# Cutting the scores below the 64th with Relu and a subtraction instead of a VectorE compare, in an attention kernel on eight cores

### What does this kernel compute?

```python
# per image: h = edge filter of the picture, [256 tokens, 256]
dots = einsum('bhid,bhjd->bhij', l2norm(q), l2norm(k)) * 10.0   # 16 heads, 260 keys (4 of memory)
dots = einsum('hg,bgij->bhij', W_pre_th, dots)                  # mix over heads
dots = where(causal, -max, dots)
vk = top_k(dots, 64)[0][..., -1:]                               # the 64th largest score of each row
attn = softmax(where(dots < vk, -max, dots), axis=-1)
attn = einsum('hg,bgij->bhij', W_post_th, attn)                 # mix over heads
out = einsum('bhij,bhjd->bhid', attn, v) * head_scale * sigmoid(x @ Wg + bg)
h = h + out @ Wo
h = h + relu(layernorm(h) @ w1 + b1) @ w2 + b2
```

### What does the change do?

`cut_and_sum` goes. VectorE now writes a bias out of the cut (`give_cut`). ScalarE computes Relu(2^70 * (cut - score)), which is zero for what is kept and huge for what is not; GpSimd subtracts it from the scores (`drop`), and ScalarE then takes the exponential of that and its sum. Rows with few keys, whose cut is found from the low end, are copied out of PSUM with their sign turned, and no longer turned by VectorE. The maximum of rows that are not searched from the top comes from a reduction. Scaling the mixing matrix moves from ScalarE to GpSimd. There are three buffers in place of two for `probs` and `mix_n`; the products of a slot (`pt_ps`) are issued three slots later instead of one, behind the score products of the slot. `values` and `gate_heads` of the image before move to slot 1. The tile `x_in` now lies in `wide`, for room. The loop over the two middle images is written out.

```diff
...
-MASKED = -1e30
+MASKED = -1e16
...
 SCHEDULE = {
-    0: (("prev", "values", 0, 3), ("cur", "softmax"), ("prev", "values", 3, 4), ("prev", "gate_heads", 0, 3),
-        ("prev", "move_h"), ("prev", "gate_heads", 3, 4), ("next", "load_x"), ("cur", "v", 0, 1), ("next", "gray")),
-    1: (("cur", "v", 1, 4), ("cur", "softmax"), ("cur", "keep_h")),
-    2: (("cur", "softmax"), ("cur", "v", 4, 5), ("next", "edges", 0, 1)),
+    0: (("cur", "softmax"), ("next", "load_x"), ("next", "gray")),
+    1: (("prev", "values", 0, 3), ("cur", "softmax"), ("prev", "values", 3, 4), ("prev", "gate_heads", 0, 3),
+        ("prev", "move_h"), ("prev", "gate_heads", 3, 4), ("cur", "v", 0, 2)),
+    2: (("cur", "softmax"), ("cur", "keep_h"), ("cur", "v", 2, 5), ("next", "edges", 0, 1)),
...
 LAST_SCHEDULE = {
-    0: (("prev", "values", 0, 1), ("prev", "gate_heads", 0, 1), ("prev", "values", 1, 2),
-        ("prev", "gate_heads", 1, 2), ("cur", "softmax"), ("prev", "values", 2, 4), ("cur", "v", 0, 1)),
-    1: (("prev", "gate_heads", 2, 3), ("cur", "softmax")),
-    2: (("cur", "softmax"), ("prev", "move_h"), ("prev", "gate_heads", 3, 4)),
+    0: (("cur", "softmax"),),
+    1: (("prev", "values", 0, 4), ("cur", "softmax"), ("prev", "gate_heads", 0, 2), ("cur", "v", 0, 1)),
+    2: (("cur", "softmax"), ("prev", "gate_heads", 2, 3), ("prev", "move_h"), ("prev", "gate_heads", 3, 4)),
...
-    11: (("cur", "gate", 3, 4), ("own", "own_values", 0), ("prev", "xn2_t"), ("prev", "add_b2"), ("cur", "softmax")),
-    12: (("cur", "softmax"), ("own", "own_project", 0)),
-    13: (("own", "own_norm", 0), ("cur", "softmax"), ("prev", "ffn_up", 0, 4), ("prev", "ffn_down", 0, 1)),
-    14: (("cur", "softmax"), ("prev", "ffn_down", 1, 2), ("own", "own_xn_t", 0), ("prev", "add_output"),
+    11: (("cur", "gate", 3, 4), ("prev", "xn2_t"), ("prev", "add_b2"), ("cur", "softmax")),
+    12: (("cur", "softmax"), ("prev", "ffn_up", 0, 4)),
+    13: (("own", "own_values", 0), ("cur", "softmax"), ("prev", "ffn_down", 0, 2), ("own", "own_project", 0)),
+    14: (("cur", "softmax"), ("own", "own_norm", 0), ("prev", "add_output"), ("own", "own_xn_t", 0),
         ("own", "own_b2", 0)),
...
-    def before(s, order):
-        return (s - 1, order) if s else (NP - 1, ORDER)
+    def third(s):
+        return s % 3 if s < NP - 1 else 1
+    def finished(s, order, first):
+        if s < 2:
+            return [] if first else [(NP - 2 + s, ORDER)]
+        return [(n, order) for n in ([s - 3] if s < NP - 1 else [s - 3, s - 2]) if n >= 0]
...
+    def rounds(p):
+        return max(plan(2 * p + k)[1] for k in range(2))
+    def inverted_in(s, order):
+        return s if s + 1 == NP or rounds(order[s + 1]) >= 7 else s + 1
+    def inverted(s, order):
+        return [n for n in (s - 1, s) if n >= 0 and inverted_in(n, order) == s]
+    def negated(p):
+        return any(plan(2 * p + k)[0] == "low" for k in range(2))
...
-        x_in = sb("x_in", [P, C, TT, D])
...
-        probs = sb("probs", [P, 2, 2, J])
+        probs = sb("probs", [P, 3, 2, J])
+        under = sb("under", [P, 2, J])
+        spare = sb("spare", [P, N])
         work = sb("work", [P, 2, J])
-        mix_n = sb("mix_n", [P, 2, 2, P])
+        mix_n = sb("mix_n", [P, 3, 2, P])
...
+        x_in = wide[:, 2:2 + C * TT, :].rearrange("p (c t) d -> p c t d", c=C)
...
-            with eng.Fori(1, B - 1) as i:
+            for i in range(1, B - 1):
...
-                    pool.tensor_tensor(own, own, future[:], ALU.add).then_inc(scores_ready, 1)
+                    pool.tensor_tensor(own, own, future[:], ALU.subtract if negated(order[s]) else ALU.add).then_inc(scores_ready, 1)
+            def drop(s, order):
+                for k in range(2):
+                    kind = plan(2 * order[s] + k)[0]
+                    if kind == "all":
+                        continue
+                    n = cols(2 * order[s] + k)
+                    kept = under[:, k, 0:n]
+                    pool.wait_ge(under_ready, tally(under_ready))
+                    pool.tensor_tensor(kept, scores[:, s % 4, k, 0:n], kept, ALU.add if kind == "low" else ALU.subtract
+                                       ).then_inc(kept_ready, 1)
+            def normalise_mix(s):
+                pool.wait_ge(inv_ready, tally(inv_ready))
+                for k in range(2):
+                    pool.tensor_scalar(mix_n[:, third(s), k, :], post_mix[:], inv_total[:, s % 4, k:k + 1], 1.0, ALU.mult, ALU.mult
+                                       ).then_inc(mix_ready, 1)
...
+                drop(s, order)
+                for n in inverted(s - 1, order) if s else [] if first else inverted(NP - 1, ORDER):
+                    normalise_mix(n)
...
-                if not (s == 0 and first):
-                    post_products(*before(s, order))
                 if s + AHEAD < NP or not last:
                     score_products(*later(s, AHEAD, order))
+                for done in finished(s, order, first):
+                    post_products(*done)
...
-                act.wait_ge(scores_free, tally(scores_free))
...
-                    ins = act.copy(scores[:, s % 4, ks[0]:ks[-1] + 1, 0:n],
-                                   score_ps[r][:, at:at + len(ks) * n].rearrange("p (k n) -> p k n", n=n))
+                    ins = act.mul(scores[:, s % 4, ks[0]:ks[-1] + 1, 0:n],
+                                  score_ps[r][:, at:at + len(ks) * n].rearrange("p (k n) -> p k n", n=n), sign)
...
             def exponentials(s, order):
-                act.wait_ge(max_ready, tally(max_ready))
-                for k in range(2):
-                    b = 2 * order[s] + k
-                    n = cols(b)
-                    kind = plan(b)[0]
-                    act.activation(probs[:, s % 2, k, 0:n], scores[:, s % 4, k, 0:n], ACT.Exp,
-                                   bias=neg_max[:, s % 2, k:k + 1], scale=-1.0 if kind == "low" else 1.0,
-                                   accum_out=total[:, s % 2, k:k + 1] if kind == "all" else None).then_inc(exp_ready, 1)
-            def normalise_mix(s, order):
-                act.wait_ge(inv_ready, tally(inv_ready))
-                for k in range(2):
-                    act.mul(mix_n[:, s % 2, k, :], post_mix[:], inv_total[:, s % 2, k:k + 1]).then_inc(mix_ready, 1)
+                p = order[s]
+                kinds = [plan(2 * p + k)[0] for k in range(2)]
+                sign = -1.0 if negated(p) else 1.0
+                views = [(scores[:, s % 4, k, 0:cols(2 * p + k)], under[:, k, 0:cols(2 * p + k)]) for k in range(2)]
+                whole = kinds.count("all")
+                if whole:
+                    act.wait_ge(all_ready, tally(all_ready, whole))
+                if whole < 2:
+                    act.wait_ge(cut_ready, tally(cut_ready))
+                for k, (src, dst) in enumerate(views):
+                    if kinds[k] != "all":
+                        act.activation(dst, src, ACT.Relu, bias=cut_bias[:, s % 4, k:k + 1],
+                                       scale=STEEP if kinds[k] == "low" else -STEEP).then_inc(under_ready, 1)
+                for k, (src, kept) in enumerate(views):
+                    if kinds[k] != "all":
+                        act.wait_ge(kept_ready, tally(kept_ready))
+                    act.activation(probs[:, third(s), k, 0:cols(2 * p + k)], src if kinds[k] == "all" else kept, ACT.Exp, bias=neg_max[:, s % 4, k:k + 1], scale=sign,
+                                   accum_out=total[:, s % 4, k:k + 1]).then_inc(exp_ready, 1)
...
-                    exponentials(0, order)
                     return
-                if not (s == 0 and first):
-                    copy_probs(*before(s, order))
                 if s + AHEAD < NP or not last:
                     copy_scores(*later(s, AHEAD, order))
-                at["slot"], at["order"], at["more"] = s, order, s + 1 < NP or not last
+                for done in finished(s, order, first):
+                    copy_probs(*done)
...
+                    if not at["first"]:
+                        act.wait_ge(wide_free, tally(wide_free))
...
-                    normalise_mix(at["slot"], at["order"])
-                    if at["more"]:
-                        exponentials(*later(at["slot"], 1, at["order"]))
+                    exponentials(at["slot"], at["order"])
...
             def find_max(s, order):
+                plans, src, _ = views(s, order)
                 dve.wait_ge(scores_ready, tally(scores_ready, 2))
-                for k, src in enumerate(views(s, order)[1]):
-                    dve.max(top8[:, s % 2, k, :], src).then_inc(max_step[k], 1)
-            def give_max(s, order):
-                plans, src, _ = views(s, order)
                 for k in range(2):
-                    dve.wait_ge(max_step[k], tally(max_step[k]))
-                    if plans[k][0] == "low":
-                        dve.tensor_scalar(src[k], src[k], -1.0, None, ALU.mult).then_inc(max_step[k], 1)
```

(129 more changed lines are left out.)

### What did one profiled run look like?

One profiled execution on the slowest core, in us unless ns is written; L12 is line 12 of the kernel. 1 busy time (PEld: TensorE's weight loads), 2 busy tenths in 40 slices (PEclk: granted clock), 3 DMA queues, 4 the chain that ended last, 5 costly groups with the idle time before them and its releaser, 6 DMA issues.

```text
span 570.5 us, 10346 instructions; the slowest of 8 cores (562.7 to 570.5 us)
## 1 busy us (share of the span) xinstructions
PE 472.4 (83%) x2598; PEld 341.9 (60%) x2598; DVE 456.0 (80%) x2375; ACT 283.5 (50%) x910; POOL 175.6 (31%) x344
## 2 busy tenths in 40 slices
PE   5896777948968899889599999988699688678986
PEld 4575644637645446776478546756577456457865
DVE  5310645999996979899998699999988999899911
ACT  1045583526666335657575266565771454634301
POOL 2414332422464142215811143228411211321001
PEclk9588797987976699999879999999789899589998
DMA  5830123100101221111011311111011001210000
GB/s 200 258 129 17 17 39 76 30 12 15 20 1 22 36 65 22 25 29 20 11 19 23 92 21 19 27 20 21 8 30 39 16 15 19 45 16 2 19 10 9
DMA packets 26483, 21.61 MB, mean 38 GB/s; under 512 B 9588, under 2 KB 25140, under 8 KB 26432
## 3 DMA queue, kind: packets, MB, share of 16 engines
q1 hardware_dynamic: 22464, 15.75, 13.7%
q10 hardware_dynamic: 3968, 5.31, 2.9%
HBM read 10.83 MB, written 1.05 MB: 21 GB/s over the span
## 4 chain that ended last, share of the span: by engine, by line
PE 37%; DVE 37%; ACT 10%; issue 5%; POOL 5%; DMA 3%; SPq 1%; ACTq 0%; DVEq 0%; POOLq 0%
DVE work L1471 14%; DVE cut L1477 12%; PE pt_ps L792 5%; PE bank L880 3%; PE score_ps L777 3%; PE bank L824 3%; PE bank L1052 3%; DVE probs L1493 3%; PE bank L1003 3%; PE bank L956 2%; PE bank L844 2%; DMA by_row<-dots 2%; DVE work L1461 2%; PE bank L983 2%; DVE top L1437 2%
## 5 line engine op out<-in xcount | busy, mean ns | idle before, releaser
L1477 DVE MAX8 cut<-work 128x8 f32<-128x132 f32 (+20 forms) x588 | 171.4, 331 | 0.4
L1471 DVE MATCH_REPLACE8 work<-cut,work 128x244 f32<-128x244 f32 (+20 forms) x492 | 159.0, 330 | 0.0
L792 PE MATMUL pt_ps<-mix_n,probs 128*128 128x128 f32 (+16 forms) x400 | 72.7, 308 | 24.9 <-ACT mix_n L1163 24.7
L623 POOL TENSOR_TENSOR scores<-scores,future 128x8 f32<-128x8 f32 x128 | 23.8, 207 | 213.7 <-ACTq L1143 211.8
L792 PEld LDWEIGHTS pt_ps<-mix_n,probs 128*128 128x128 f32 (+16 forms) x400 | 48.7, 168 | 55.6 <-ACT mix_n L1163 37.5
L1437 DVE MAX8 top<-scores 128x8 f32<-128x44 f32 (+31 forms) x128 | 31.3, 286 | 56.0 <-POOL scores L623 48.9
L1163 ACT ACTIVATE mix_n<-post_mix,inv_total 128x128 f32<-128x128 f32 x128 | 44.4, 395 | 59.1 <-DVE inv_total L1503 51.2
L777 PE MATMUL score_ps<-by_row,pre_mix 128*128 128x232 f32 (+16 forms) x136 | 52.7, 480 | 12.3 <-POOL by_row L636 12.0
L1177 ACT COPY pt<-pt_ps 128x128 f32<-128x128 f32 (+14 forms) x196 | 40.8, 265 | 44.0 <-PE pt_ps L792 40.8
L636 POOL TENSOR_TENSOR by_row<-by_row,k_rows 128x448 f32<-128x448 f32 (+12 forms) x64 | 49.0, 766 | 34.9 <-DMA by_row<-dots 34.7
L880 PE MATMUL bank<-k_t,q_t 64*128 64x132 f32 (+1 forms) x256 | 44.5, 436 | 16.4 <-ACT wide L1333 9.7
(11 more groups left out here) (181 smaller groups left out, 809.6 us busy)
## 6 DMA issues: line engine op xcount, KB each, us to landing
x_in<-in_x_dram ACTq DMA_DIRECT2D x3, 768.0 KB, 5.5
w_sb<-in_L_ffn_w_dram SPq DMA_DIRECT2D x2, 1024.0 KB, 16.9
by_row<-dots SPq DMA_DIRECT2D x8, 130.0 KB
wq_sb<-in_L_attn_Wq_dram ACTq DMA_DIRECT2D x1, 1024.0 KB, 11.3
wk_sb<-in_L_attn_Wk_dram ACTq DMA_DIRECT2D x1, 1024.0 KB, 12.5
wv_sb<-in_L_attn_Wv_dram SPq DMA_DIRECT2D x1, 1024.0 KB, 6.7
wo_sb<-in_L_attn_Wo_dram SPq DMA_DIRECT2D x1, 1024.0 KB, 13.2
wg_sb<-in_L_attn_Wg_dram SPq DMA_DIRECT2D x1, 1024.0 KB, 14.4
```

The costliest lines, as they stand in the source:

```text
L792: last_mm = pe.matmul(pt_ps[k][0:j1 - j0, P * t:P * t + P], probs[:, s % 2, k, j0:j1], mix_n[:, s % 2, k, :], start=True, stop=True)
L1471: dve.match_replace(wrk[k], cut8[:, k, :], src[k] if r == 1 else wrk[k], TAKEN).then_inc(block_step[k], 1)
L1477: dve.max(cut8[:, k, :], wrk[k]).then_inc(block_step[k], 1)
```

### How long did it take before?

| | before |
|---|---|
| median of 3 runs | 578.36 us (575.36 to 579.72) |
| profiled execution, its own time | 572.24 us |
| its span, slowest core | 570.5 us |
| cores | 562.7 to 570.5 us |
| PE (TensorE) busy | 472.4 us, 83% |
| DVE (VectorE) busy | 456.0 us, 80% |
| ACT (ScalarE) busy | 283.5 us, 50% |
| POOL (GpSimd) busy | 175.6 us, 31% |
| chain that ended last | PE 37%, DVE 37%, ACT 10%, POOL 5% |

### What happened to the run time?

Slower: a run takes 12.7% more time than it did.

The changed kernel takes 651.17 us (median of 4 runs, 648.05 to 653.72), the kernel before 578.36 us beside it (median of 3, 575.36 to 579.72; a fourth took 597.41). The ratio is 1.127, with a 95% interval of 1.121 to 1.133: slower, by 73 us.

A forecast was written before the change was run, and what follows sets the result against it. VectorE was taken to set the pace in the attention slots, with TensorE close behind. Of some 45 us less VectorE work, 60% or 27 us was counted: 578.4 - 27 = 551 us, between 535 and 568 us.

The forecast's parts named there:

- The step that failed: In the attention slots, ScalarE's Relu and sums and GpSimd's subtractions and scaling were counted as nothing at their present load.
- The term on VectorE: In the attention slots, 39.5 + 8.1 and 5.8 us go, about 9 us comes: some 45 us less VectorE work.
- The gain from it: Over the slots, 60% of the 45 us shows, 27 us, as TensorE has only about 56 us of idle time.
- The other end: Longer chain and GpSimd delay masks and scaled rows; each of 64 slots ends 0.2 us later, about 591 us; chance 0.05.
- The waits for the mixing matrix: In the slots, three buffers and later products take away most of TensorE's 24.7 us wait for the scaled mixing matrix.

### Why was the prediction wrong?

**The main cause.** GpSimd works through its instructions in their order, and the change put into that order, in every slot with a cut, a subtraction that waits for a Relu on ScalarE. The Relu comes late in ScalarE's own order, behind copies that wait for TensorE's products issued in the same slot. Behind the subtraction stand the mixing matrix, the scaled key rows, without which TensorE cannot start the next scores, the background operations and the next slot's masks. TensorE, ScalarE and GpSimd are so in step, once a slot. With Relu and subtraction left out and the rest of the change kept, the kernel took 563.4 us in place of 651.2. With Relu alone it took 584.4 us. With both done but nobody waiting for the result inside the slot it took 641.5 us. So of the 88 us that the detour costs, about 21 are Relu's time and place on ScalarE and 57 the subtraction in GpSimd's line, its work and its waiting together. The last 10, ScalarE's wait for the answer, are not clear of the noise. In the profile GpSimd stood 80.3 us before the subtraction, and TensorE's wait for key rows was 68.3 us where it was 12.0 in the kernel before.

**What stays open.** No run separates the 51.2 us that the subtractions take from the time that GpSimd stands before them, and the runs near it point both ways. In the kernel before, GpSimd's key rows were made to wait for ScalarE's scaled mixing matrix, with no work added, in all images but the last: the time was 571.2 us beside 574.0 without it, no loss. In the changed kernel, 16 slow background operations on GpSimd, powers of 2.92 us each, were made short, which took 42.0 us off it and gave 28 us (623.0). Both speak for the work. Moving 45 us of mixing matrix from GpSimd to ScalarE, which became busy 34.6 us longer, changed the time by less than 2 us (649.6), and putting the key rows ahead of the subtraction, with all work kept, gave 21 us (629.8). So the place in the line counts too.

The Trainium skill ("TensorE: Matmul & The Clock Gate", "Architectural detail: the array is 16× 32×32, not 1× 128×128") has ScalarE, VectorE and GpSimd as strict first-in, first-out queues. The trace agrees: in the slot of the changed kernel from 189.4 us on, GpSimd stood 5.11 us before the subtraction with the key rows behind it, and TensorE, done with its products at 195.1 us, idled 3.61 us until they came.

**The step that failed.** The prediction came to 551 us, and 651.2 were measured. It gave ScalarE and GpSimd their new work and counted nothing for it "at their present load", 85 and 46 us busy of the 150 from 330 to 480 us. That is the error: the load of an engine says how much more it can do, not when it is done. In place of nothing, the new Relu and subtraction cost 88 us. GpSimd was busy 41% of the changed kernel's span, and still its share of the chain went from 5% to 19% and TensorE waited 68.3 us for it. What had to be asked was what each new instruction waits for, and who stands behind it in the same line.

**The term on VectorE.** The prediction forecast some 45 us less work there; the profile has 35.9 (456.0 to 420.1). By the rows of its groups it was counted rightly: 39.5 + 8.1 + 5.8 us went, 9.5 us for the bias came, and the small operations for the maximum fell from 11.0 to 8.6 us, 46.3 us together. But the durations of such rows overlap: the eight costliest groups of VectorE in the kernel before add up to 483.4 us where the engine was busy 456.0. What a group takes by its row was more than what its removal gave.

**The gain from it.** The prediction turned 60% of that relief into 27 us. Even with the whole detour left out the kernel was only about 12 us faster than before (563.4 against 575.1). There TensorE waited 40.8 us for key rows and was on the chain for 47% of the span. So that step was too high as well, independent of the detour.

**The other end.** The prediction named the right way to a slower kernel: GpSimd delaying masks and key rows. It priced it at 0.2 us a slot, 13 us together, against 73 us measured, or 1.1 us for each of 64 slots, and gave it 1 chance in 20. The price was a guess with no row behind it. Rows for a larger one were there: TensorE's transposed products of one slot, whose copies ScalarE must do before anything behind them, take microseconds. From the chain of the kernel before (start, duration, what):

```profile
185.16 2.60 PE pt_ps L792 x8
...
529.61 1.28 PE pt_ps L792 x8
```

Sixteen took 5.27 us in a slot of the changed kernel, from 189.8 us on, where the granted clock was near 0.50.

**The waits for the mixing matrix.** The prediction counted on the third buffers and the later products to take away most of TensorE's 24.7 us of waiting for the scaled mixing matrix. This step held as far as it went: the 24.7 us are gone from the profile of the changed kernel. But 68.3 us of waiting for key rows stood in their place. When the key rows were put first, 17.0 us of waiting for the mixing matrix came back and the kernel took 629.8 us, 21 us less than with them last.

**What the clock added.** Over the whole kernel the same matmuls are busy 41.6 us longer, and TensorE idles 39.4 us more. Where the second image starts, the changed kernel has these stages (busy time of each engine, then the granted TensorE clock):

```profile
180.00:190.00 10.00, 5.07 (x23) 4.27 (x24) 8.66 (x53) 7.03 (x28) 8.17 (x19) 0.67 0.18 26
190.00:200.00 10.00, 6.39 (x19) 3.46 (x19) 10.00 (x43) 3.39 (x15) 3.08 (x7) 0.50 0.07 12
200.00:210.00 10.00, 6.08 (x23) 3.25 (x24) 8.52 (x42) 4.92 (x19) 2.74 (x7) 0.50 0.44 108
210.00:220.00 10.00, 10.00 (x72) 5.81 (x70) 3.80 (x13) 0.00 (x0) 6.21 (x9) 0.50 0.02 4
```

The kernel before has there:

```profile
180.00:190.00 10.00, 7.42 (x22) 4.22 (x21) 10.00 (x60) 5.47 (x21) 3.99 (x12) 0.50 0.18 27
190.00:200.00 10.00, 8.96 (x62) 4.68 (x62) 9.56 (x39) 2.96 (x12) 2.38 (x5) 0.66 0.18 29
200.00:210.00 10.00, 10.00 (x69) 5.78 (x66) 7.13 (x29) 2.26 (x9) 4.81 (x8) 1.00 0.29 87
```

Both go down to 0.50, the lower of the clock's two levels (1.2 in place of 2.4 GHz). The kernel before, with TensorE busy 7 to 9 of 10 us, is back at 1.00 from 200 us on. The changed kernel, with TensorE busy 5 to 6 of 10 us, stays at 0.50 into the dense work that follows. The chain of the kernel before and that of the changed kernel show what that does to the same 96 matmuls of the value products:

```profile
194.25 9.39 PE bank L824 x96
```

```profile
209.02 14.63 PE bank L878 x96
```

The gaps of the detour are not the whole story of the clock. With the detour left out TensorE's busy time was back (473.6 us, clock 0.90 on that core), though the first of these groups still took 14.61 us. With Relu alone put back TensorE idled only 2.0 us more than without the detour (91.4 against 89.4 on the slowest cores), and yet its matmuls were busy 20.5 us longer (494.1). So the sum of the idle time did not tell what the clock would cost; why it fell where it did was not tested. The Trainium skill ("TensorE: Matmul & The Clock Gate", "What's actually happening") says that the throttled state is the default and that activity releases it. The fall after gaps agrees, but from 210 to 220 us TensorE was busy all of the 10 us and the clock still stood at 0.50.

**What was not the cause.** With the loop over the middle images put back the kernel took 657.1 us, so writing it out did not cost the time. With VectorE's early reciprocals put off, and key rows and mixing matrix ahead of the subtraction, it took 646.2 us in one run. VectorE's wait for exponentials fell from 56.5 to 12.1 us there, and the kernel was slower than with the key rows ahead alone (629.8). Nor did the added work on GpSimd make single instructions longer: VectorE's MAX8 for the cut took 331 ns on average before and after, and GpSimd's key rows 766 and 760 ns.

### What carries over to other kernels?

Before work is moved to an engine with idle time, write down what each moved instruction waits for and what stands behind it in that engine's order; if something that the busiest engine needs stands behind it, the idle time is no room for it. A handover inside a slot, from A to B and back to A, also ties B to everything that A does before it. Where gaps come of it on TensorE, look for their price twice, once as idle time and once as a lower clock for the dense work after them.

### What did the runs show of the hardware that was not expected?

GpSimd raises 16 values a partition to a power in 2.92 us, where its subtraction of 128 x 68 to 260 scores took 0.53 us on average. Reading ScalarE's sum after each exponential takes 0.186 us, 18.6 us for 100 of them. The same 2598 matmuls were busy between 471.1 and 514.1 us in the profiles of the eleven kernels, with mean granted clocks of 0.82 to 0.90 on the slowest cores, with nothing changed in the matmuls themselves. From 210 to 220 us of the changed kernel TensorE was busy without a break at a granted clock of 0.50, where the same value products ran at 1.00 in the kernel before from 200 us on.
